# Row-by-row fetches of one column: four groups of every seven in place of every second group

**Profiler page.** The page is one execution under the profiler, slowest core; times in us unless marked ns, Lnnn a source line. Parts: engine busy times, 40 slices in busy tenths (PEclk is TensorE's granted clock), DMA queues, the critical chain, the costliest instruction groups (busy, mean ns, idle before and its releaser), DMA issues. The chain is left out here.

```text
span 7037.4 us, 57437 instructions
## 1 busy us (share of the span) xinstructions
PE 622.6 (9%) x2404; PEld 427.6 (6%) x2404; DVE 3414.9 (49%) x6208; ACT 986.3 (14%) x3084; POOL 5000.7 (71%) x5251
## 2 busy tenths in 40 slices
PE   2100000000001430000000000168310000000000
PEld 2100000000000430000000000034100000000000
DVE  9465665656656665444444444488222222222223
ACT  2122222222222120000000000067100000000000
POOL 7777777777776567777777777632577777777776
PEclk7555555555555665555555555589655555555555
DMA  5467677676775523444444444355333333333333
GB/s 201 134 217 223 204 224 217 215 224 206 222 219 178 156 105 118 119 119 119 118 119 118 119 121 120 110 181 201 133 110 109 109 108 109 109 108 109 109 108 97
DMA packets 344911, 1045.33 MB, mean 149 GB/s; under 512 B 111529, under 2 KB 139564, under 8 KB 306594
## 3 DMA queue, kind: packets, MB, share of 16 engines
q1 hardware_dynamic: 157746, 670.54, 26.8%
q0 software_dynamic: 172192, 365.19, 20.4%
q10 hardware_dynamic: 14544, 5.93, 0.3%
HBM read 527.27 MB, written 513.96 MB: 148 GB/s over the span
## 5 line engine op out<-in xcount | busy, mean ns | idle before, releaser
L1155 POOL DMA_INDIRECT edge_rows<-table_a,src_i x1568 | 1483.9, 946 | 478.2 <-issue 478.2
L2100 POOL DMA_INDIRECT edge_rows<-table_rel,rel_row x1523 | 1440.6, 946 | 506.0 <-issue 463.4
L1155 POOL DMA_INDIRECT edge_rows<-table_b,src_i x1523 | 1440.8, 946 | 464.9 <-issue 464.9
L2182 DVE TENSOR_TENSOR edge_rows<-edge_rows,ps 128x1024 f32<-128x1024 f32 x195 | 238.0, 1221 | 1390.3 <-DMA edge_rows<-table_rel,rel_row 1386.9
L1297 DVE TENSOR_TENSOR z<-edge_rows,dst_logit 128x16 f32<-128x16 f32 (+1 forms) x196 | 40.6, 207 | 1597.5 <-DMA edge_rows<-table_b,src_i 946.7
L1278 DVE TENSOR_TENSOR edge_rows<-edge_rows,ps 128x1032 f32<-128x1032 f32 (+1 forms) x390 | 484.0, 1241 | 86.7 <-ACT edge_rows L1212 69.6
L1273 DVE TENSOR_TENSOR ps<-edge_rows,ps 128x1032 f32<-128x1032 f32 (+1 forms) x390 | 485.6, 1245 | 8.6 <-ACT edge_rows L1212 1.9
L1212 ACT ACTIVATE edge_rows<-edge_rows,weight_decay 128x129 f32<-128x129 f32 x1568 | 470.2, 389 | 0.0
L882 PE MATMUL ps<-ident,edge_rows 128*128 128x128 f32 x16 | 3.9, 425 | 3466.3 <-DVE edge_rows L1278 2014.7
L1215 ACT ACTIVATE ps<-weight_decay 128x128 f32<-128x128 f32 x98 | 27.5, 281 | 1813.2 <-DVE weight_decay L1317 1813.2
L2131 ACT ACTIVATE ps<-keep 128x16 f32<-128x16 f32 x98 | 19.7, 201 | 1855.9 <-DVE edge_rows L2182 1850.4
(11 more groups left out here) (294 smaller groups left out, 3189.2 us busy)
## 6 DMA issues: line engine op xcount, KB each, us to landing
sums_a<-edge_rows SPq DMA_DIRECT2D x98, 2064.0 KB, 8.2
sums_b<-edge_rows SPq DMA_DIRECT2D x98, 1120.0 KB, 4.6
edge_rows<-in_ea SPq DMA_DIRECT2D x98, 1024.0 KB, 11.8
sums_rel<-edge_rows SPq DMA_DIRECT2D x98, 1024.0 KB, 4.2
table_rel<-rel SPq DMA_DIRECT2D x98, 512.0 KB, 3.0
edge_rows<-table_b SPq DMA_DIRECT2D x2880, 0.5 KB
edge_rows<-table_b ACTq DMA_DIRECT2D x2880, 0.5 KB
edge_rows<-table_rel ACTq DMA_DIRECT2D x2880, 0.5 KB
```

Of the source, the lines that this page charges most:

```text
L1155: e.indirect_dma_start(out=rows[:, s, i, 0:L.W], out_offset=None, in_=L.table, in_offset=bass.IndirectOffsetOnAxis(ap=src[:, at:at + 1], a ...
L2100: e.indirect_dma_start(out=rows[:, s, i, :], out_offset=None, in_=table_rel, in_offset=bass.IndirectOffsetOnAxis(ap=rel_row[:, at:at + 1], ...
L2182: i = e.tensor_tensor(steps(g)[:, t, :, :], steps(g)[:, t, :, :], old, ALU.add)
```

**Starting point.**

- median of 3 runs (range): 7037.06 us (7036.39 to 7037.4)
- the profiled execution, its span: 7039.65 us, 7037.4 us
- POOL (GpSimd) busy: 5000.7 us, 71%
- DVE (VectorE) busy: 3414.9 us, 49%
- ACT (ScalarE) busy: 986.3 us, 14%
- indirect DMAs in `edges_a`, `edges_b`, `edges_rel`: 1568, 1523, 1523
- single-row DMAs of SyncE and of ScalarE, in each of the two later sweeps: 2880 and 2880

**Reference program.**

```python
# second layer: for each edge a row of h (and its logit) is fetched by src, weighted, summed by dst
h = (x @ W).reshape(n, H, C)
alpha = a_src[src_a] + a_dst[dst_a] + a_edge
...
out = jax.ops.segment_sum(alpha[:, :, None] * h[src_a], dst_a, num_segments=n)

# fourth layer: for each edge a row of h is fetched by (relation, src) and summed by dst
h = jnp.einsum('nd,rdo->rno', x, W_rel)
msg = h[edge_type, src]
agg = jax.ops.segment_sum(msg, dst, num_segments=n)
out = jax.nn.relu(out + agg / deg)
```

**Patch.** The helped groups are now those from 7 to 96 whose number leaves 0, 2, 4 or 6 when divided by 7: 51 groups in each of the two sweeps in place of 45. Groups 6 and 7 of each round (13 and 14, 20 and 21, ...) are neighbours, so that once in seven turns a queue fetches two quarters, and once in the other six turns. The first quarter's row numbers of a turn are loaded into the registers at the end of the turn before, ahead of that turn's wait for the sums and of its store; the second quarter's are loaded between the two. In the first stage, four small strided copies in place of one pick the columns of row numbers, for each of the two sweeps.

```diff
--- before.py
+++ after.py
@@ -205,16 +205,16 @@
 
     LAST = GC - 1
 
-    def every(n, first):
-
-        return {g: h for h, g in enumerate(range(first, NG - 1, n))}
-
-    def helped_columns(ap, place):
-
-        at = [natural(g, LAST) for g in place]
-        return ap[:, at[0]:at[-1] + 1:at[1] - at[0]]
-
-    helped_b = every(2, 7)
+    ROUND, HELPED = 7, 4
+    helped_b = {g: h for h, g in enumerate(g for g in range(7, NG - 1) if g % ROUND % 2 == 0)}
+
+
+    def helped_columns(ap, places, i):
+
+        groups = [g for g in helped_b if g % ROUND == 2 * i]
+        at, first = natural(groups[0], LAST), helped_b[groups[0]]
+        n, step = len(groups), ROUND * GS
+        return places[:, first:first + HELPED * (n - 1) + 1:HELPED], ap[:, at:at + step * (n - 1) + 1:step]
 
     class Helped:
 
@@ -228,20 +228,29 @@
         def all_by_pool(self, slot):
             return self.by_pool[max(g for g in range(NG) if g % self.NS == slot)]
 
-        def fetch(self, e, regs, g, p0, n):
-
-            if g not in self.place:
-                return
-            h, s = self.place[g], g % self.NS
-            e.wait_ge(*self.stored[s].at(16 * (g // self.NS)))
-            e.wait_ge(*self.summed.at(g - self.NS + 2))
-            for p in range(p0, p0 + n, len(regs)):
-                m = min(len(regs), p0 + n - p)
-                e.load(regs[0:m], self.index[h:h + 1, p:p + m])
-                for i in range(m):
-                    row = e.snap(regs[i])
-                    e.dma_start(self.rows[p + i:p + i + 1, s, LAST, 0:self.W], self.table[bass.ds(row, 1), :]
-                                ).then_inc(self.fetched[h % 3].sem, 16)
+        def quarters(self, g):
+
+            return [(i, p) for i, p in ((g + 1, 0), (g, P // 4)) if i in self.place]
+
+        def load(self, e, regs, g, p):
+
+            h = self.place[g]
+            e.load(regs, self.index[h:h + 1, p:p + len(regs)])
+
+        def fetch(self, e, regs, g, p0):
+
+            for n, (i, p) in enumerate(self.quarters(g)):
+                s = i % self.NS
+                if n:
+                    self.load(e, regs, i, p0 + p)
+                e.wait_ge(*self.stored[s].at(16 * (i // self.NS)))
+                e.wait_ge(*self.summed.at(i - self.NS + 2))
+                for k, reg in enumerate(regs):
+                    row, at = e.snap(reg), p0 + p + k
+                    e.dma_start(self.rows[at:at + 1, s, LAST, 0:self.W], self.table[bass.ds(row, 1), :]
+                                ).then_inc(self.fetched[self.place[i] % 3].sem, 16)
+            for i, p in self.quarters(g + 1)[0:1]:
+                self.load(e, regs, i, p0 + p)
 
         def wait(self, e, g):
             if g in self.place:
@@ -635,7 +644,8 @@
                 t = then(e.tensor_copy(tmp_e[:, :], src[:, :]))
                 then(e.memset(helped_f[:, :, :], 0.0))
                 e.wait_ge(*step.at(step.n))
-                e.tensor_copy(helped_f[:, 0, 0:len(helped_b)], helped_columns(tmp_e, helped_b)).then_inc(helped_floated.sem, 1)
+                for i in range(HELPED):
+                    e.tensor_copy(*helped_columns(tmp_e, helped_f[:, 0, :], i)).then_inc(helped_floated.sem, 1)
                 e.wait_ge(*zero_stored.at(N_ZERO))
                 t = then(e.tensor_copy(zero[:, :], typ[:, :]))
                 yield
@@ -644,7 +654,8 @@
                 yield
                 e.wait_ge(*step.at(t))
                 then(e.tensor_copy(rel_row[:, :], tmp_e[:, :]))
-                e.tensor_copy(helped_f[:, 1, 0:len(helped_b)], helped_columns(tmp_e, helped_b)).then_inc(helped_floated.sem, 1)
+                for i in range(HELPED):
+                    e.tensor_copy(*helped_columns(tmp_e, helped_f[:, 1, :], i)).then_inc(helped_floated.sem, 1)
                 yield
 
             e.wait_ge(*dst_loaded.at(16))
@@ -738,7 +749,7 @@
                     table.t_project(e, i - 1)
                 if inside(i):
                     table.t_turn(e, i)
-            e.wait_ge(*helped_floated.at(2))
+            e.wait_ge(*helped_floated.at(2 * HELPED))
             for i in range(2):
                 done = e.transpose(ps[:, 7, i * P:(i + 1) * P], helped_f[:, i, :], ident[:, :])
             done.then_inc(helped_turned.sem, 1)
@@ -1189,8 +1200,7 @@
                 e.dma_start(sum_rows(L.sums, g), rows[:, g % NS, :, :].rearrange("p (t k) w -> p t (k w)", t=GS)
                             ).then_inc(stored[g % NS].sem, 16)
                 if L.AE:
-                    helped.fetch(e, regs_sync, g + 4, 0, P // 4)
-                    helped.fetch(e, regs_sync, g + 3, P // 4, P // 4)
+                    helped.fetch(e, regs_sync, g + 3, 0)
             for s in range(NS):
                 e.wait_ge(*stored[s].at(16 * turns(NG, NS, s)))
             crossing.q_row(e)
@@ -1216,8 +1226,7 @@
                 if L.AE:
                     e.activation(R[:, :, L.A0:L.W].rearrange("p (t k) h -> p t k h", t=GS),
                                  group_columns_of_heads(edge_logit[:, :, :], g), ACT.Copy).then_inc(terms_copied.sem, 1)
-                    helped.fetch(e, regs_scalar, g + 3, P // 2, P // 4)
-                    helped.fetch(e, regs_scalar, g + 2, 3 * P // 4, P // 4)
+                    helped.fetch(e, regs_scalar, g + 2, P // 2)
             crossing.scalar(e)
 
         def vector(e):
@@ -2130,8 +2138,7 @@
                     e.wait_ge(*summed.at(g - 1))
                 e.activation(ps[:, 4 + g % 2, 0:GC].rearrange("p (t k) -> p t k", t=GS), group_columns(keep[:, :], g), ACT.Copy
                              ).then_inc(keep_copied.sem, 1)
-                helped.fetch(e, regs_scalar, g + 2, P // 2, P // 4)
-                helped.fetch(e, regs_scalar, g + 1, 3 * P // 4, P // 4)
+                helped.fetch(e, regs_scalar, g + 1, P // 2)
 
         def tensor(e):
             e.wait_ge(*self_loaded.at(32))
```

**Effect.** New time over old: 0.9983, so close to no change.

The changed kernel takes 7023.68 us (median of 14 runs, 7021.24 to 7036.83) against 7036.73 us for the kernel before (14 runs). The ratio is 0.9983, with a 95% interval of 0.9976 to 0.9991: a real gain, of 12 us by the ratio (6 to 17 us), in its middle just under 0.2%. One of the runs before, of 8166 us, was disturbed, and the ratio leaves it out. The profiled executions have spans of 7037.4 and 7021.8 us, 15.6 us apart.

What follows compares the result with a forecast made beforehand. The prediction took GpSimd's gathers to bound both sweeps: twelve fewer at 1.25 us take 15.0 us off the time before, with up to half a microsecond for first-stage copies. It forecast 7022.3 us, range 7020 to 7045 us.

Steps and rivals of the forecast that it cites:

- GpSimd bounds both sweeps and each gather is on the path: Both sweeps: GpSimd sets the pace with 1523 gathers of 1.25 us each, never waiting for slot or store in layer two.
- Twelve gathers give 15.0 us: Both sweeps: six gathers fewer in each, twelve times 1.25 us, all 15.0 us on the path.
- The 4.5 us between a store and the first row: SyncE's queue: 4.5 us read as a register load slowed by store traffic, expected to cost 1.9 us if loaded ahead.
- The strongest way to the other side: SyncE's queue itself pauses 4.5 us after a store; seven groups need 158 us, ending near 7500 us; slower had chance 0.18.
- Both queues fit into GpSimd's 135 us for seven groups: Row-fetching queues: eight quarters take SyncE 127 to 134 us and ScalarE 133 us, narrowly within GpSimd's 135 us.
- the upper figure: SyncE's seven groups: perhaps 134 us in place of 127 us, if each store delays the rows by a microsecond.
- The 1.9 us: Both queues: cost of each quarter's register load ahead of the wait, from ScalarE's gap between last activation and first row.
- ScalarE was put at 133 us: ScalarE's queue over seven groups: 8 x (14.3 + 1.9) + 7 x 0.5 = 133 us.
- The slots absorb the doubled turn: Both sweeps: the doubled turn, once in seven, is absorbed by slots fetched several groups ahead.

**Why the prediction was right.**

The forecast was 7022.3 us, range 7020 to 7045 us; measured were 7023.68 us. **The cause of the measured gain is that twelve indirect gathers fewer, at 1.25 us each, are issued by GpSimd, which sets the pace of both sweeps.** The profiled gather stretches became 7.8 and 8.1 us shorter, with six gathers taken from each.

- *GpSimd bounds both sweeps and each gather is on the path: right.* After the change it waited 0.3 us for a slot in the second layer and 0.6 us in the relation sweep. With 44 gathers given back to it, by helping only every fourth group, the kernel took 57 us more (45 to 67 us) than the kernel before, where 44 x 1.25 = 55 us were expected.
- *Twelve gathers give 15.0 us: right, and the profiled pair gave 15.6 us.* The medians give 13.1 us, the ratio 12 us (6 to 17 us). At the end of `edges_b`, 2.4 us were paid back, as VectorE waited there for late rows. Whether more such payments explain the slightly smaller difference of the medians stays open, since only one run of each is seen in a trace, and runs of one kernel differ by some 5 us.
- *The 4.5 us between a store and the first row are a slowed register load, not a pause of the queue: right.* With the numbers loaded ahead, the first row follows 0.2 us behind the store's issue. With the load put back behind the store and the new groups kept, 4.3 to 4.9 us came back. The trace of the kernel before held the proof already: ScalarE's load, which no store of its own queue precedes, took 2.15 us in `edges_b` and 4.1 us in `edges_rel`, beside SyncE's store. The strongest way to the other side, a queue that pauses by itself after a store and so a time near 7500 us, was therefore void.
- *Both queues fit into GpSimd's 135 us for seven groups: wrong.* This is the step that failed. SyncE was put at 127 to 134 us and took 139.7 us in `edges_b` and 137.7 us in `edges_rel`. Two terms were too small. The 32 rows behind a store took 14.7 us, not 13.6 us, for which only the upper figure had a reserve, of a microsecond a store. The load cost 2.4 us, not 1.9 us, eight times in a round, and 0.2 us more pass behind each store: together the 4 to 6 us above 134 us. The 1.9 us had been read from the end of an activation to the first row, but the load starts while the activation still runs, and took 2.1 us itself. ScalarE was put at 133 us and took 139.4 us in the same round of `edges_b` (132.5 to 139.8 us in its rounds after the first): its rows were quicker (12.9 us), but the moved load often fell on SyncE's store, 4.7 us in place of 1.9 us. Its slow load in `edges_rel`, 4.1 us already before the change, had been left out of the sum. SyncE hardly waited any more: 2.5 us in 1550 us of `edges_b`.
- *The slots absorb the doubled turn: right, but they carried far more than was said of them.* They were called on for the one turn in seven in which a queue fetches two quarters (64 rows in place of 32); in fact they had to hold the arrears of a whole sweep, some 12 rounds of 2.5 to 4.5 us. They held them, but for 2.4 us. That the time came out as forecast is here luck: the forecast had no term for 30 to 55 us of arrears in a sweep, and it came true because the sweep ended before they reached GpSimd. With three of every five groups helped, a round ran 102.5 us against 96.3 us of GpSimd, the arrears no longer fitted, and the kernel took 134 us more than the one before.

Both parts of the change are needed, though one of them earns nothing by itself. The early loads alone, with every second group helped as before, gave a ratio of 1.0001 (0.9992 to 1.001). The new groups alone, with the loads behind the store, took 120 us more than the kernel before.

The chances leaned to a gain of over 0.2%, 0.57 against 0.25 for within it. The measured gain, 0.17% by the ratio and 0.19% by the medians, is within 0.2%, so the likelier of the two did not come; the bound lay only one microsecond from the forecast.

**What to carry to other kernels.**

Where two engines share a loop's transfers, add up each queue's own turn (stores, register loads, row issues) beside the bounding engine's turn, and count over one whole round of an uneven pattern: the helper's limit may lie a few per cent off, as here, where 51 groups gained 13 us and 54 groups lost 134 us, each against the kernel before on its own chip. A helper that is slightly too slow costs nothing while its arrears over the whole loop fit into the buffers ahead; read this at the end of the loop, from what the last groups wait for, and not only in its middle. Keep a burst of register loads away from a large store, also one that another engine's queue has just issued, and read its length for each engine and each sweep: here ScalarE's differed by a factor of two between two sweeps of the same kernel.

**What the runs showed of the hardware.**

- A load of 32 row numbers into registers took mostly 2.1 to 2.3 us when no store had just been issued (about 0.07 us each), and 3.7 to 4.9 us when it began within a microsecond of a store of 1.0 to 1.1 MB, whichever queue had issued that. In the kernel after, ScalarE's loads that began 3 us or more behind the store, which lands after 4.2 to 4.6 us, took 2.1 to 2.6 us again. What in the store slows them is not shown. The Trainium skill, on the page "DMA: Bandwidth & Descriptors", section "Latency and other measured facts", gives a floor of some 600 ns for a `tensor_load` and says that the compiler unrolls by four to amortize it. The traces agree in so far as 32 numbers in one load took far less than 32 times that.
- Single rows of 0.5 KB are issued by one queue at 0.40 to 0.45 us each. A store issued just ahead does not block them, but it lengthened 32 of them by 1.1 us (13.6 to 14.7 us). So moving the load from behind the store to ahead of it gave a turn of SyncE in `edges_b` only about 1 us (18.1 to 18.8 us with the new groups alone, 17.3 to 17.9 us with the early loads too) and not the 2 to 3 us by which the load's two lengths differ.
- The pitch of an indirect gather, 1.25 us, did not move with 13% more single-row transfers beside it (2880 to 3264 for each queue and sweep).
